# Ends of a second attention layer: query/key weights loaded and split first, the last batch's softmax sums handled by matmuls

### Which function is being tuned?

```python
def _L1_cond_ref(x, subject_id, weight, bias):
    return jnp.einsum('bnh,boh->bno', x, weight[subject_id]) + bias[subject_id][:, None, :]

def _L1_attn_ref(x, Wq, bq, Wk, bk, Wv, bv, Wo, bo):
    B, S, D = x.shape
    H, Hd = (16, 16)
    q = (x @ Wq + bq).reshape(B, S, H, Hd).transpose(0, 2, 1, 3)
    k = (x @ Wk + bk).reshape(B, S, H, Hd).transpose(0, 2, 1, 3)
    v = (x @ Wv + bv).reshape(B, S, H, Hd).transpose(0, 2, 1, 3)
    scores = jnp.einsum('bhsd,bhtd->bhst', q, k) / jnp.sqrt(jnp.float32(Hd))
    causal = jnp.tril(jnp.ones((S, S), dtype=bool))
    scores = jnp.where(causal, scores, jnp.float32(-jnp.inf))
    attn = jax.nn.softmax(scores, axis=-1)
    out = jnp.einsum('bhst,bhtd->bhsd', attn, v)
    return out.transpose(0, 2, 1, 3).reshape(B, S, D) @ Wo + bo

# whole program
x = x + _L0_attn_ref(_L0_cond_ref(x, ...), ...)
x = x + _L0_ffn_ref(_L0_cond2_ref(x, ...), ...)
x = x + _L1_attn_ref(_L1_cond_ref(x, ...), ...)
x = x + _L1_ffn_ref(_L1_cond2_ref(x, ...), ...)
```

### What does the change do?

At the start, the load of the q and k weights is issued ahead of all constants, and their split is put ahead of the other work of ScalarE and VectorE in this block; the projections wait for that split alone, and the low part of the v weights is made after the first batch's q and k low parts. At the end, the last batch's sums no longer go through DRAM: `sum_last` picks the sum rows out of `att` by matmul, VectorE inverts them straight from PSUM, `spread_last` spreads the reciprocals over the partitions by matmul, and VectorE multiplies them into `att` in place. Groups 0 to 2 are one step and group 3 another. The `sel_sum` and `sel_spread` tensors are constants of zeros and ones. The two output maps go to two PSUM banks in pieces. Batches 0 to 2 keep the way through DRAM.

```diff
@@ -1570,6 +1570,8 @@
     no_shift = sb("no_shift", [2, S], F16)
     w_o = sb("l1_w_o", [P, NG, D], F32)
     b_o = sb("b_o", [P, DC], F32)
+    sel_sum = sb("l1_sel_sum", [P, NG, H], F32)
+    sel_spread = sb("l1_sel_spread", [H, NG, P], F32)
     ident16 = sb("ident16", [P, P], F16)
     identb = sb("identb", [P, P], BF16)
     later_key = sb("later_key", [P, P], BF16)
@@ -1589,6 +1591,7 @@
     att = sb("l1_att", [P, 2, NG, S], F32)
     spread = sb("l1_spread", [P, NG, S], F32)
     den = sb("l1_den", [P, H * S // P], F32)
+    last_rec = spread[0:H, 0:2, :]
     flat = prob[:, :, :].rearrange("p s n -> p (s n)")
     stage = flat[:, 0:2 * DC * D]
 
@@ -1634,6 +1637,9 @@
     sums_in = sem("sums_in")
     den_done = sem("b_den_done")
     rec_out = sem("rec_out")
+    last_sums = sem("last_sums")
+    last_recs = sem("last_recs")
+    last_spread = sem("last_spread")
     spread_in = sem("spread_in")
     att_norm = sem("b_att_norm")
     pe_o = sem("b_pe_o")
@@ -1643,7 +1649,7 @@
 
     sc_ps = ps[:, 4:7, :].rearrange("p c n -> p (c n)")
     consts = [(wv[:, :, :], "wv"), (bv[:, :], "bv"), (bqk[:, :, :], "bqk"), (w_o[:, :, :], "l1_wo"),
-              (b_o[:, :], "b_o"), 
+              (b_o[:, :], "b_o"), (sel_sum[:, :, :], "sel_sum"), (sel_spread[:, :, :], "sel_spread"),
               (ident16[:, :], "ident16"), (identb[:, :], "identb"), (later_key[:, :], "later_key"), (later_row[:, :], "later_row"),
               (net_b1[:, 0, :], "f_b1"), (b2_f[:, :], "f_b2_rows"), (second[:, :], "second")]
     ALL_CONSTS = 16 * len(consts)
@@ -1671,9 +1677,9 @@
 
     @block.sync
     def _(sp):
+        sp.dma_start(stage, t["wqk"]).then_inc(w_in, 16)
         for dst, name in consts:
             sp.dma_start(dst, t[name]).then_inc(const_in, 16)
-        sp.dma_start(stage, t["wqk"]).then_inc(w_in, 16)
         sp.wait_ge(cleared, 4)
         sp.wait_ge(const_in, ALL_CONSTS)
         for a in range(2):
@@ -1736,8 +1742,6 @@
             if b + 1 < B:
                 for p in range(STACKS):
                     stack(b + 1, p)
-        gather_sums(B - 1)
-        spread_sums(B - 1)
 
     @block.tensor
     def _(pe):
@@ -1848,6 +1852,34 @@
             for g in range(NG):
                 mm = pe.matmul(ps[:, AUX, :], w_o[:, g, m * P:m * P + P], spread[:, g, :], start=(g == 0), stop=(g == NG - 1))
             mm.then_inc(pe_o, 1)
+
+        def sum_last(groups, n):
+
+            pe.wait_ge(att_done, NG * (B - 1) + max(groups) + 1)
+            if n == 0:
+                pe.wait_ge(x_done, DC * (B - 1))
+            for g in groups:
+                rows = slice(0, 12) if n == 0 else slice(0, 4)
+                mm = pe.matmul(ps[rows, AUX, :], sel_sum[:, g if n == 0 else 0, rows], att[:, (B - 1) % 2, g, :],
+                               start=(g == groups[0]), stop=(g == groups[-1]))
+            mm.then_inc(last_sums, 1)
+
+        def spread_last(groups, n):
+
+            pe.wait_ge(last_recs, n + 1)
+            pe.wait_ge(row_max, TILES_B * B)
+            rows = slice(0, 12) if n == 0 else slice(0, 4)
+            for g in groups:
+                pe.matmul(ps[:, g % 3, :], sel_spread[rows, g if n == 0 else 0, :], last_rec[rows, n, :], start=True, stop=True).then_inc(last_spread, 1)
+
+        def last_output(m, groups):
+
+            pe.wait_ge(att_norm, (B - 1) * NG + max(groups) + 1)
+            pe.wait_ge(exp_done, B * H)
+            for g in groups:
+                mm = pe.matmul(ps[:, 4 + m, :], w_o[:, g, m * P:m * P + P], att[:, (B - 1) % 2, g, :], start=(g == 0), stop=(g == NG - 1))
+            if 3 in groups:
+                mm.then_inc(pe_o, 1)
 
         def between(b, p, at):
 
@@ -1884,14 +1916,17 @@
                     row_scores(nb, np_, 1, 0)
                     row_scores(nb, np_, 1, 1)
                 scores(b, 2 * p + 1)
+                if b == B - 1 and p == PAIRS - 1:
+                    sum_last(range(NG - 1), 0)
                 between(b, p, 1)
 
         for m in range(DC):
             linear_map(0, m)
+        pe.wait_ge(w_done, 1)
+        for n in range(2 * DC):
+            project(0, n)
         pe.wait_ge(const_in, ALL_CONSTS)
         pe.wait_ge(w_done, 2)
-        for n in range(2 * DC):
-            project(0, n)
         pe.wait_ge(v_ones, 1)
         pe.wait_ge(qk_lo_done, 2 * DC)
         for a in range(2):
@@ -1899,9 +1934,15 @@
             row_scores(0, 0, a, 1)
         for b in range(B):
             heads(b)
+        spread_last(range(NG - 1), 0)
         weigh(B - 1, NG - 1)
-        for m in range(DC):
-            output(B - 1, m)
+        last_output(0, range(2))
+        sum_last((NG - 1,), 1)
+        last_output(0, (2,))
+        last_output(1, range(3))
+        spread_last((NG - 1,), 1)
+        last_output(0, (3,))
+        last_output(1, (3,))
 
     @block.scalar
     def _(act):
@@ -1975,12 +2016,12 @@
                 elif b + 1 < B:
                     second_keys(b + 1, p + STACKS - PAIRS)
 
+        act.wait_ge(w_in, 16)
+        act.activation(flat_hi, stage, ACT.Copy).then_inc(whi_done, 1)
         for m in range(DC):
             map_out(0, m)
         act.wait_ge(const_in, ALL_CONSTS)
         act.activation(wv_hi[:, :, :], wv[:, :, :], ACT.Copy).then_inc(whi_done, 1)
-        act.wait_ge(w_in, 16)
-        act.activation(flat_hi, stage, ACT.Copy).then_inc(whi_done, 1)
         for n in range(2 * DC):
             high_part(0, n)
         for p in range(STACKS):
@@ -2000,11 +2041,9 @@
             dve.wait_ge(y_hi_done, b + 1)
             dve.tensor_tensor(y_lo[:, :, :], y[:, :, :], y_hi[:, :, :], ALU.subtract).then_inc(y_lo_done, 1)
 
+        dve.wait_ge(whi_done, 1)
+        dve.tensor_tensor(flat_lo, stage, flat_hi, ALU.subtract).then_inc(w_done, 1)
         map_low(0)
-        dve.wait_ge(whi_done, 1)
-        dve.tensor_tensor(wv_lo[:, :, :], wv[:, :, :], wv_hi[:, :, :], ALU.subtract).then_inc(w_done, 1)
-        dve.wait_ge(whi_done, 2)
-        dve.tensor_tensor(flat_lo, stage, flat_hi, ALU.subtract).then_inc(w_done, 1)
         dve.wait_ge(cleared, 4)
         dve.wait_ge(v_ones, 1)
 
@@ -2090,15 +2129,24 @@
 
         for n in range(2 * DC):
             low_part(0, n)
+        dve.wait_ge(whi_done, 2)
+        dve.tensor_tensor(wv_lo[:, :, :], wv[:, :, :], wv_hi[:, :, :], ALU.subtract).then_inc(w_done, 1)
         for a in range(2):
             maxima(0, 0, a)
         turn_maxima(0, 0)
         for b in range(B):
             heads(b)
-        invert_sums(B - 1)
-        normalize(B - 1)
+        for n, groups in enumerate((range(NG - 1), (NG - 1,))):
+            rows = slice(0, 12) if n == 0 else slice(0, 4)
+            dve.wait_ge(last_sums, n + 1)
+            dve.reciprocal(last_rec[rows, n, :], ps[rows, AUX, :]).then_inc(last_recs, 1)
+            for g in groups:
+                dve.wait_ge(last_spread, g + 1)
+                last = att[:, (B - 1) % 2, g, :]
+                dve.tensor_tensor(last, last, ps[:, g % 3, :], ALU.mult).then_inc(att_norm, 1)
         for m in range(DC):
-            residual(B - 1, m)
+            dve.wait_ge(pe_o, (B - 1) * DC + m + 1)
+            dve.scalar_tensor_tensor(x_all[:, B - 1, m, :], ps[:, 4 + m, :], b_o[:, m:m + 1], x_all[:, B - 1, m, :], ALU.add, ALU.add).then_inc(x_done, 1)
 
     @block.gpsimd
     def _(pool):
```

### What did one profiled run look like?

The page is one execution under the profiler, slowest core; times in us unless marked ns, Lnnn a source line. Parts: engine busy times, 40 slices in busy tenths (PEclk is TensorE's granted clock), DMA queues, the critical chain, the costliest instruction groups (busy, mean ns, idle before and its releaser), DMA issues. The chain is left out here.

```text
span 1693.3 us, 22723 instructions
## 1 busy us (share of the span) xinstructions
PE 1414.8 (84%) x7732; PEld 706.4 (42%) x7732; DVE 984.8 (58%) x1662; ACT 797.8 (47%) x1142; POOL 469.4 (28%) x521
## 2 busy tenths in 40 slices
PE   5987888879777899999367777874999989989988
PEld 1433324334233466665234434442344444445443
DVE  4746765666436689998956656562424344334444
ACT  2824724625415798888224423331424434434453
POOL 1410801603405652221079999400000000000000
PEclk8989997988877999999679999997998999989989
DMA  8990020000004541111241312011210010010000
GB/s 269 279 63 1 25 90 0 25 0 10 17 0 126 173 120 48 54 51 62 82 142 49 72 31 64 21 46 27 70 50 1 1 62 0 0 63 0 1 13 13
DMA packets 84430, 94.06 MB, mean 56 GB/s; under 512 B 33334, under 2 KB 67782, under 8 KB 82806
## 3 DMA queue, kind: packets, MB, share of 16 engines
q1 hardware_dynamic: 75942, 75.70, 17.6%
q0 software_dynamic: 5328, 15.62, 2.7%
q10 hardware_dynamic: 3072, 1.58, 0.4%
HBM read 57.06 MB, written 29.45 MB: 51 GB/s over the span
## 5 line engine op out<-in xcount | busy, mean ns | idle before, releaser
L2614 DVE SCALAR_TENSOR_TENSOR c_h_lo<-ps,c_h_hi 128x512 f16<-128x512 f32 x96 | 65.9, 690 | 145.1 <-ACT c_h_hi L2500 145.1
L1400 DVE TENSOR_SCALAR_CACHE_REDUCE below<-mag_w,trial 128x2048 bf16<-128x2048 f32 x62 | 145.3, 2344 | 1.6 <-DVE trial L1392 0.2
L1933 ACT ACTIVATE l_prob<-ps 128x1280 f32<-128x1280 f32 x64 | 79.2, 1237 | 139.0 <-PE ps L1822 137.7
L2034 DVE TENSOR_REDUCE l_mx<-ps 128x1 f32<-128x128 f32 (+3 forms) x256 | 110.4, 483 | 52.3 <-PE ps L1800 52.3
L1323 ACT ACTIVATE rows<-mag_w,trial 128x2048 bf16<-128x2048 f32 x62 | 124.3, 2006 | 33.3 <-DVE trial L1392 31.1
L2500 ACT ACTIVATE c_h_hi<-ps 128x512 f16<-128x512 f32 x96 | 57.1, 596 | 146.2 <-PE ps L2335 146.2
L878 POOL TENSOR_TENSOR prob<-prob,causal 128x256 f32<-128x256 f32 x64 | 52.2, 816 | 220.2 <-DVE prob L722 218.6
L2333 PE MATMUL ps<-c_h_hi,net_hi 128*128 128x512 f16 x256 | 99.8, 390 | 7.4 <-DVE c_h_lo L2689 4.4
L2334 PE MATMUL ps<-c_h_lo,net_hi 128*128 128x512 f16 x256 | 99.5, 389 | 0.0
L2335 PE MATMUL ps<-c_h_hi,net_lo 128*128 128x512 f16 x256 | 99.2, 387 | 0.0
L2685 DVE TENSOR_TENSOR c_h_f<-gelu,p_b 128x512 f32<-128x512 f32 x64 | 44.2, 692 | 91.1 <-ACT gelu L2541 91.1
(11 more groups left out here) (428 smaller groups left out, 3724.0 us busy)
## 6 DMA issues: line engine op xcount, KB each, us to landing
slots<-rows SPq DMA_DIRECT2D x1, 17280.0 KB, 69.2
w_first<-in_experts SPq DMA_DIRECT2D x48, 256.0 KB, 3.4
x_row<-slots SPq DMA_DIRECT2D x39, 128.5 KB
w_hi<-routed_out SPq DMA_DIRECT2D x8, 512.0 KB, 8.5
l_spread<-rec_d SPq DMA_DIRECT2D x16, 256.0 KB, 5.2
type_stage<-in_type_wi SPq DMA_DIRECT2D x4, 1024.0 KB, 4.9
type_stage<-in_type_wo SPq DMA_DIRECT2D x4, 1024.0 KB, 7.0
prob<-in_l_up SPq DMA_DIRECT2D x1, 2304.0 KB, 8.4
```

The source lines that it names most:

```text
L1400: dve.tensor_scalar(below[:, :], values[:, :], limit, 0.0, ALU.is_lt, ALU.add, accum_out=into).then_inc(counted, 1)
L1933: act.activation(prob[:, h % SLOTS, :], sc_ps[:, 0:SCW], ACT.Exp, scale=HD ** -0.5).then_inc(exp_done, 1)
L2034: dve.tensor_reduce(mx[:, p % 2, qt, a:a + 1], ps[:, tile % 3, 0:qt * P + P], AX, ALU.max).then_inc(row_max, 1)
L2614: dve.scalar_tensor_tensor(h_lo[:, q % 4, :], ps[:, q % 4, :], 0.0, h_hi[:, q % 4, :], ALU.max, ALU.subtract).then_inc(h_lo_done, 1)
```

### How fast was the old version?

| | |
|---|---|
| median of 3 runs (lowest to highest) | 1708.95 us (1703.36 to 1710.63) |
| the profiled execution's own time | 1695.54 us |
| its span | 1693.3 us |
| mean granted TensorE clock over the span | 0.916 |
| busy share of the span: TensorE / VectorE / ScalarE / GpSimd | 84% / 58% / 47% / 28% |
| 842.0 to 855.4 us: TensorE / VectorE / ScalarE busy | 6.06 / 8.68 / 4.12 us |
| 1158 to 1178 us: TensorE / VectorE / ScalarE busy | 2.13 / 3.05 / 0.43 us |
| granted clock, 842.0 to 855.4 / 880 to 1140 / 1158 to 1178 us | 0.63 / 0.97 / 0.58 |

### Did it help?

Change in run time: -1.1%.

| | before | after |
|---|---|---|
| median | 1708.29 us (6 runs, 1700.54 to 1710.63) | 1687.96 us (6 runs, 1680.37 to 1691.49) |
| ratio | | 0.9886, 95% interval 0.9857 to 0.9916 |
| profiled execution's own time / span | 1695.54 / 1693.3 us | 1689.22 / 1687.0 us |
| mean granted clock of the profiled execution | 0.916 | 0.92 |

The change took 20.3 us off the medians, 19.5 us by the ratio (0.0114 x 1708.3). (The span is the time from the first to the last instruction. The granted clock is the share of its full speed at which TensorE was let run.)

A forecast was written before the change was run, and what follows sets the result against it. The prediction took a single chain of waits before a barrier, at both ends of the layer 1 attention, as the bound. Savings of 2.5 us (start) and 10 (end) took 1709 us to 1696.5, range 1689 to 1704.

The forecast's parts named there:

- The low part of y becomes the last wait: Start of layer 1 attention: with q and k weights split first, projections wait last for y's low part, ready at 852.23.
- I take 2.5 us of these 3.1: Start of the block: gain put at 2.5 us, as ScalarE's earlier split may delay y if the load lands late.
- The low v weights fit into the wait for the stacking DMAs: Start of the block: making the low v weights is hidden under the wait for the stacking DMAs.
- The chain through the two reciprocals, 12.4 us at full clock, less 2.5 for half clock: End of the block: sums, reciprocals, spreads, last weighing and output pieces end the residual 12.4 us earlier; half clock costs 2.5.
- Sum: 2.5 + 10: Whole kernel: 2.5 us at the block's start plus 10 at its end give 12.5 us, from 1709 to 1696.5.

### Why the prediction missed its range

Forecast were 12.5 us, 2.5 at the start of the block and 10 at its end, a time of 1696.5 us and a range of 1689 to 1704. Measured were 19.5 us and, on a second timing, 17.4, a median of 1687.96 us. The direction was right, and both chains became shorter in the way described; the sum was too small. Three of its terms missed. The start was sized at 2.5 us, where its stretch became 6.0 us shorter. The end was sized at 10, where the tail became 7.7 shorter. These two errors nearly cancel: together the two stretches gave 13.8 us, which would have met the range. The step that carried the time out of it is that the sum puts everything outside the two stretches at nothing: some 4 to 6 us of the measured gain are not in the two stretches, and their cause stays open.

The main cause of the measured outcome is the one named: at the end of the block, where nothing else runs before the barrier, the last batch's softmax sums no longer go through DRAM. It is the largest part that a run shows, though less than half of the whole. With the end changed alone the kernel was 7.7 us faster (ratio 0.9955, 0.9925 to 0.9985), and the tail fell from 34.6 and 36.4 us in two traces of the old code to 27.4, 29.1 and 27.7 in three of the new. The second cause is the start: changed alone it gave 3.9 us (0.9977, 0.9953 to 1.0002, so the time alone does not prove it), and its stretch was shorter in all four traces that have it.

Step by step:

- *"The low part of y becomes the last wait"*: right. TensorE's idle time before the first projection is ended by `y_lo` and is 3.2 us in place of 7.2.
- *"I take 2.5 us of these 3.1"*: too small by more than half, if one goes by the stretch. In the first trace the first projection came 4.0 us earlier in the block, and the first row scores 3.6 to 7.4 us earlier (20.4 to 23.4 us into the block over four traces, against 27.0 to 27.8 in four with the old start). First, nothing on this chain was held up: the weights landed 3.8 us after their issue, and y's high part was done at the same place of the block as before. Second, `y_lo` took 1.23 us in place of 2.15, and the weights' low part 1.23 in place of 2.17. In the trace before, both met GpSimd's own subtraction; the rows for `y_lo`, and then GpSimd's cast in the trace after:

```profile
849.30 0.61 POOL L2149 CAST net_hi<-n_stage 128x512 f16<-128x512 f32 x1 [3.53 <-DMA n_stage<-in_s_wi]
850.00 1.16 POOL L2151 TENSOR_TENSOR net_lo<-n_stage,net_hi 128x512 f16<-128x512 f32 x1
```

```profile
854.27 1.40 POOL L2197 CAST net_hi<-n_stage 128x512 f16<-128x512 f32 x1 [4.61 <-DMA n_stage<-in_s_wi]
```

  GpSimd's subtraction ran from 850.00 to 851.16, and `y_lo`, shown as begun at 850.08, ended at 852.23, which is 1.07 us behind it; in the trace after `y_lo` began before GpSimd's cast, which then took 1.40 us where it took 0.61. The Trainium skill, SBUF — State Buffer, section Who interferes with whom, says that a VectorE instruction with two inputs in SBUF and a GpSimd instruction that reads SBUF contend for a shared pair of ports, which is an exclusive lock; the trace agrees that the later one waits, by 0.9 us on `y_lo` and 0.8 on the cast. GpSimd came later this time because it waited for a load of its own: its cast began 8.25 us into the block, against 7.17 before. Third, the projections ran at full clock from the first on in three of the four traces with the shorter wait, and began at half clock in all four with the old one. This is most of why those stretches are 20.4 to 21.0 us and not 23.4: half clock took 3.4 to 3.7 us of them and 6.6 of the fourth.
- *"The low v weights fit into the wait for the stacking DMAs"*: right, they end at 865.65, and the row scores at 869.50 wait for a DMA.
- *The chain through the two reciprocals, 12.4 us at full clock, less 2.5 for half clock*: the order and the waits were as forecast, each reciprocal took 3.35 us on 12 and on 4 partitions as on 16, and the weighing stood behind the first one. The charge for the clock was too small. From the last exponential's start to the last residual's end the sum at full clock was 21.2 us and the trace has 26.4. Of these 5.2 us half clock took 4.1 (6.5 and 4.5 in the two other traces of this tail), where 2.5 were charged: the spreads took 4.13 us for a forecast 2.6, the weighing 4.40 for 2.36. The other 1.1 are spread over the steps: from the end of the second reciprocal to the end of the last residual, at full clock, 4.85 us passed for a forecast 4.3. The tail gained 7.3 us in the first trace and 7.7 on average (35.8 over three old tails, 28.0 over three new ones), not 10.
- *"Sum: 2.5 + 10"*: the errors in the two terms go opposite ways, and the two stretches together are 13.8 us shorter (27.4 to 21.4 over four old and four new starts, 35.8 to 28.0), near the forecast. What the sum puts at nothing is the rest of the program. Two of its parts gained nothing in the two traces of the whole change: the block began at 846.0 and 844.5 us, against 842.1 and 842.2 in two traces of the old code, and its middle took 287.2 and 290.7 us, against 284.2 and 289.5. That leaves the last block, 503.0 and 503.6 us against 504.6 and 511.1. It differs by the clock: less what half clock took, it is 479.0 to 480.5 us in eight traces.

How far that last part belongs to the change is open. In its favour: the mean granted clock was 0.920 over 12 executions of the whole change and 0.912 over 29 of the kernel before, and what the start and the tail save in half clock (3.7 and 6.2 us of 1700, by the two traces each) makes up only some 0.006 of these 0.008. The rest, 0.002 of the span, is an estimated 3 to 5 us in the rest of the program. The halves alone show less of it: their mean clocks were 0.913 (start) and 0.915 (end), 0.004 above the old one in sum. Against it: half clock took 25.6 to 30.8 us from the last block with the old tails (four traces) and 23.8 to 27.4 with the new ones (four), ranges that overlap. And keeping TensorE busy through the old tail left the last block at 509.5 us; half clock took the same from each 20 us of its first 420 as in the kernel with the end changed alone, so that another tail need not show there at all. The halves alone sum to 11.6 us and the whole gave 19.5 and 17.4, with 4 to 6 us to either side on each: that the halves do more together than apart is likely, not shown.

### What carries over to other kernels?

Where a block ends behind a barrier, its last results deserve another route than the ones before: what runs hidden in the next batch's work stood open for some 18 us at the end. With a few selection matmuls and two reciprocals of 3.35 us in its place the tail was 7 to 8 us shorter. When such a chain is summed, the stretches behind TensorE's waits (3.2 to 3.4 us here) have to be costed at both levels of the clock: half clock took 4.1 to 6.5 us in three traces of a tail that lasted 27 to 29. And before one profiled execution is set against another, look at what unchanged code did between them: here the untouched stretches moved by up to 8 us.

### What did the runs show of the hardware that was not expected?

- Twenty float32 matmuls that nothing reads, put where TensorE stood idle for 18 us, made the old kernel 5.8 us faster (ratio 0.9966, 0.9937 to 0.9995). The output map behind them took 3.70 us in place of 6.48.
- A VectorE subtraction of 1.23 us took 2.15 where a GpSimd subtraction had begun 0.08 us before it, and a GpSimd cast of 0.61 us took 1.40 where VectorE's had begun 0.30 us before it.
- After 3.2 us without matmuls the clock was at full (2.4 GHz) in three traces of the new start and at half (1.2 GHz) in the fourth, with the same instructions ahead of it in the block.
- Eight executions of the same last block lasted 503.0 to 511.1 us, and the granted clock accounts for all of it but 1.5 us. Two of them, of kernels that differ at the start of the block before, lost the same to half clock in every 20 us of the last block.
